# Start and end of two software-pipelined layer stacks written out operation by operation, filler products taken out

### What does this kernel compute?

```python
x = x + gla(norm(x))                       # 4 x 512 x 128 in
x = x + stack(norm(x))                     # six layers, weights Wqkv, Wo, W1, W2
x = x + mamba(norm(x))
out = x + stack(norm(x))                   # the same six layers

def stack(x):
    for l in range(6):
        q, k, v = split(x @ Wqkv[l])       # 16 heads of 64
        q, k = rotary(l2norm(q) * qs[l]), rotary(l2norm(k) * ks[l])
        for each window of 32 rows:        # keys: this window and the one before
            o = softmax(mask(8 * q @ k.T)) @ v
        x = x + o @ Wo[l]                  # token shift included
        h = layernorm(x) @ W1[l] + b1[l]
        a, gate = split(h)
        x = x + (a * gelu(gate)) @ W2[l] + b2[l]
```

### What was edited?

The loop body of every engine stays as it is for the middle steps. For the first and the last few steps of each stack every engine (PE, ACT, DVE, POOL) gets a written-out list with an order of its own. In them the last two projections of the second stack's first step stand ahead of its transposes, the first step's row maximum stands ahead of the rotation of the third step on VectorE, and the last step's `pe_probs_t` stands inside the MLP of the step before. `pe_warm`, 40 products of 512 columns in the last step of each stack, is removed. Each part computes what it did, and the semaphores are the same. The fill and drain lists of the other engines, and the rest of those of PE, are of the same kind and are left out here, as are the removed `on(...)` lines, which the kernel above shows.

```diff
-        def pe_warm(s, products):
-
-            last = STACKS[stack_of(s)][1] - 1
-            if s == last:
-                PE.wait_ge(S["v_ev"], 2 * last + 2)
-                pe_busy(products, bank[0])
...
         def pe_probs_t(s, g):
 
-            if g == 0:
-                pe_warm(s, 12)
             probs_bank(s, g)
             PE.wait_ge(S["pn_done"], 2 * s + g + 1)
...
             PE.wait_ge(w2_in[layer % 2], 32 * (layer // 2 + 1))
-            pe_warm(s, 6)
             PE.wait_ge(S["hidden_done"], 3 * s + 3)
...
         def pe_stack(k):
             (first, end), on = STACKS[k], steps_of(k)
             if k == 0:
...
+                pe_qk_t(first, 0)
+                pe_proj(first + 1, 2)
+                pe_proj(first + 1, 3)
+                pe_qk_t(first, 1)
+                pe_qk_t(first, 2)
+                pe_qk_t(first, 3)
+                pe_proj(first + 1, 4)
+                pe_scores(first, 0)
+                pe_scores(first, 1)
...
+                pe_down(end - 3)
+                pe_pv(end - 2, 0)
+                pe_pv(end - 2, 1)
+                pe_pv(end - 2, 2)
+                pe_pv(end - 2, 3)
+                pe_wo(end - 2, 0)
+                pe_wo(end - 2, 1)
+                pe_center(end - 2)
+                pe_var(end - 2)
+                pe_probs_t(end - 1, 0)
+                pe_gate(end - 2)
+                pe_up(end - 2)
+                pe_probs_t(end - 1, 1)
+                pe_down(end - 2)
+                pe_pv(end - 1, 0)
+                pe_pv(end - 1, 1)
+                pe_pv(end - 1, 2)
+                pe_pv(end - 1, 3)
+                pe_wo(end - 1, 0)
+                pe_wo(end - 1, 1)
+                pe_center(end - 1)
+                pe_var(end - 1)
+                pe_gate(end - 1)
+                pe_up(end - 1)
+                pe_down(end - 1)
             else:
...
+                pe_proj(first, 0)
+                pe_proj(first, 1)
+                pe_proj(first, 2)
+                pe_proj(first, 3)
+                pe_proj(first, 4)
+                pe_proj(first, 5)
+                pe_proj(first + 1, 0)
+                pe_proj(first + 1, 1)
+                pe_proj(first + 1, 2)
+                pe_qk_t(first, 0)
+                pe_proj(first + 1, 3)
+                pe_qk_t(first, 1)
+                pe_qk_t(first, 2)
+                pe_qk_t(first, 3)
+                pe_proj(first + 1, 4)
+                pe_scores(first, 0)
+                pe_scores(first, 1)
+                pe_proj(first + 1, 5)
+                pe_proj(first + 2, 0)
+                pe_shift(first)
+                pe_qk_t(first + 1, 0)
+                pe_proj(first + 2, 1)
+                pe_qk_t(first + 1, 1)
+                pe_qk_t(first + 1, 2)
+                pe_proj(first + 2, 2)
+                pe_qk_t(first + 1, 3)
+                pe_probs_t(first, 0)
+                pe_probs_t(first, 1)
+                pe_proj(first + 2, 3)
+                pe_pv(first, 0)
+                pe_pv(first, 1)
+                pe_pv(first, 2)
+                pe_pv(first, 3)
+                pe_wo(first, 0)
+                pe_wo(first, 1)
+                pe_scores(first + 1, 0)
+                pe_scores(first + 1, 1)
+                pe_center(first)
+                pe_qk_t(first + 2, 0)
+                pe_var(first)
+                for step in range(first + 2, end - 2):
...
+                pe_probs_t(end - 2, 0)
+                pe_probs_t(end - 2, 1)
+                pe_down(end - 3)
+                pe_scores(end - 1, 1)
+                pe_pv(end - 2, 0)
+                pe_pv(end - 2, 1)
+                pe_pv(end - 2, 2)
+                pe_pv(end - 2, 3)
+                pe_shift(end - 1)
+                pe_wo(end - 2, 0)
+                pe_wo(end - 2, 1)
+                pe_center(end - 2)
+                pe_var(end - 2)
+                pe_probs_t(end - 1, 0)
+                pe_gate(end - 2)
+                pe_up(end - 2)
+                pe_probs_t(end - 1, 1)
+                pe_down(end - 2)
+                pe_pv(end - 1, 0)
+                pe_pv(end - 1, 1)
+                pe_pv(end - 1, 2)
+                pe_pv(end - 1, 3)
+                pe_wo(end - 1, 0)
+                pe_wo(end - 1, 1)
+                pe_center(end - 1)
+                pe_var(end - 1)
+                pe_gate(end - 1)
+                pe_up(end - 1)
+                pe_down(end - 1)
...
         def dve_stack(k):
             (first, end), on = STACKS[k], steps_of(k)
             if k == 0:
...
+                dve_rnorm(first + 1)
+                dve_max(first)
+                dve_sub(first)
+                dve_den(first)
+                dve_rotate(first + 2, 0)
...
```

More of the change, by code:

```diff
@@ L606, in pe_stack @@
             if k == 0:
[L607 to L632, removed]
-            else:
[L634 to L660, removed]
@@ new lines, in pe_stack @@
+                pe_scores(first + 1, 0)
+                pe_probs_t(first, 1)
+                pe_scores(first + 1, 1)
+                pe_proj(first + 2, 4)
+                pe_pv(first, 0)
+                pe_proj(first + 2, 5)
+                pe_proj(first + 3, 0)
+                pe_proj(first + 3, 1)
+                pe_pv(first, 1)
+                pe_pv(first, 2)
+                for step in range(first + 3, end - 2):
+                    pe_qk_t(step - 1, 0)
+                    pe_pv(step - 3, 3)
+                    pe_qk_t(step - 1, 1)
+                    pe_qk_t(step - 1, 2)
+                    pe_wo(step - 3, 0)
+                    pe_wo(step - 3, 1)
+                    pe_proj(step, 2)
+                    pe_qk_t(step - 1, 3)
+                    pe_center(step - 3)
+                    pe_proj(step, 3)
+                    pe_var(step - 3)
+                    pe_scores(step - 1, 0)
+                    pe_proj(step, 4)
+                    pe_gate(step - 3)
+                    pe_up(step - 3)
+                    pe_probs_t(step - 2, 0)
+                    pe_scores(step - 1, 1)
+                    pe_down(step - 3)
+                    pe_probs_t(step - 2, 1)
+                    pe_proj(step, 5)
+                    pe_pv(step - 2, 0)
+                    pe_proj(step + 1, 0)
+                    pe_proj(step + 1, 1)
+                    pe_pv(step - 2, 1)
+                    pe_pv(step - 2, 2)
@@ new lines, in act_stack @@
+                act_xs(first)
+                act_xs(first + 1)
+                act_square(first, 0)
+                act_square(first, 1)
+                act_mask(first)
+                act_square(first, 2)
+                act_square(first, 3)
+                act_rseed(first)
+                act_v(first, 0)
+                act_v(first, 1)
+                act_square(first + 1, 0)
+                act_square(first + 1, 1)
+                act_square(first + 1, 2)
+                act_qk_t(first, 0)
@@ new lines, in act_stack @@
+                act_mask(first + 1)
+                act_square(first + 2, 2)
+                act_qk_t(first + 1, 3)
+                act_probs_t(first, 0)
+                act_square(first + 2, 3)
+                act_probs_t(first, 1)
+                act_rseed(first + 2)
+                for step in range(first + 1, end - 3):
+                    act_xs(step + 2)
+                    act_v(step + 1, 0)
+                    act_v(step + 1, 1)
+                    act_square(step + 2, 0)
+                    act_square(step + 2, 1)
+                    act_exp(step)
+                    act_qk_t(step + 1, 0)
+                    act_out_t(step - 1, 0)
+                    act_qk_t(step + 1, 1)
+                    act_out_t(step - 1, 1)
+                    act_mask(step + 1)
+                    act_qk_t(step + 1, 2)
+                    act_square(step + 2, 2)
+                    act_center(step - 1)
+                    act_qk_t(step + 1, 3)
+                    act_rstd(step - 1)
+                    act_square(step + 2, 3)
+                    act_gelu_table(step - 1)
+                    act_gelu(step - 1)
+                    act_exp_table(step - 1)
+                    act_probs_t(step, 0)
+                    act_rseed(step + 2)
+                    act_probs_t(step, 1)
@@ new lines, in dve_stack @@
+                dve_tables(first)
+                dve_tables(first + 1)
+                dve_rotate(first, 0)
+                dve_rotate(first, 1)
+                dve_sumsq(first, 0)
+                dve_sumsq(first, 1)
+                dve_sumsq(first, 2)
+                dve_sumsq(first, 3)
+                dve_rotate(first, 2)
+                dve_rmax(first)
+                dve_rotate(first, 3)
+                dve_rnorm(first)
+                dve_sumsq(first + 1, 0)
+                dve_rotate(first + 1, 0)
@@ new lines, in dve_stack @@
+                dve_den(first + 1)
+                dve_sumsq(first + 3, 0)
+                dve_third(first)
+                dve_rotate(first + 3, 1)
+                dve_mid(first)
```

(116 more changed lines are left out.)

632 lines of the change are left out of this document (561 added, 71 removed).

### Where does the old version spend its time?

The page is one execution under the profiler, slowest core; times in us unless marked ns, Lnnn a source line. Parts: engine busy times, 40 slices in busy tenths (PEclk is TensorE's granted clock), DMA queues, the critical chain, the costliest instruction groups (busy, mean ns, idle before and its releaser), DMA issues. The chain is left out here.

```text
span 987.6 us, 35775 instructions; the slowest of 8 cores (974.5 to 987.6 us)
## 1 busy us (share of the span) xinstructions
PE 875.2 (89%) x14594; PEld 653.3 (66%) x14606; DVE 740.0 (75%) x1256; ACT 671.5 (68%) x1237; POOL 631.3 (64%) x544
## 2 busy tenths in 40 slices
PE   8768999999899999998799776698999999999987
PEld 3337788777777878787554223476777777777775
DVE  4679999998899899985325995666876886787652
ACT  3337888888788888887327652367677777767863
POOL 1288688787687778685401772567777777677530
PEclk9889999999999999999899999699999999999999
DMA  7423333433434424434110000234444343442320
GB/s 232 129 64 77 99 88 90 121 93 95 104 88 106 112 72 117 117 70 127 39 44 0 1 0 0 50 81 101 108 116 105 88 108 104 104 105 68 86 67 12
DMA packets 61065, 83.68 MB, mean 85 GB/s; under 512 B 14820, under 2 KB 32104, under 8 KB 60776
## 3 DMA queue, kind: packets, MB, share of 16 engines
q1 hardware_dynamic: 60904, 81.40, 32.5%
HBM read 37.11 MB, written 0.20 MB: 38 GB/s over the span
## 5 line engine op out<-in xcount | busy, mean ns | idle before, releaser
L854 DVE TENSOR_TENSOR rot_products<-psum,rot_scaled 128x1024 f32<-128x1024 f32 x168 | 203.5, 1211 | 58.3 <-issue 34.0
L1026 POOL TENSOR_TENSOR qk_rows<-rot_products 128x512 f32<-128x512 f32 x168 | 215.0, 1284 | 48.9 <-DVE rot_products L854 48.8
L1034 POOL TENSOR_TENSOR qk_rows<-qk_rows,rnorm 128x512 f32<-128x512 f32 x168 | 173.3, 1058 | 48.1 <-DVE rnorm L881 48.1
L460 PE MATMUL psum<-wqkv_hi,xs_hi 128*128 128x512 f32 x252 | 119.6, 474 | 23.4 <-DVE rot_products L854 10.6
L695 ACT ACTIVATE squares<-psum 128x512 f32<-128x512 f32 x168 | 100.1, 596 | 50.6 <-PE psum L464 46.5
L1015 POOL TENSOR_TENSOR probs<-probs,rden 128x512 f32<-128x512 f32 x84 | 95.7, 1149 | 43.9 <-DVE rden L906 43.9
L551 PEld LDWEIGHTS psum<-probs_t,v_pairs 64*64 64x64 f32 x5376 | 89.2, 134 | 46.1 <-issue 46.1
L487 PE MATMUL psum<-ident,qk_rows 128*128 128x128 f32 x672 | 101.9, 286 | 16.4 <-POOL qk_rows L1034 14.2
L861 DVE TENSOR_REDUCE sumsq<-squares 128x8 f32<-128x512 f32 x168 | 112.4, 677 | 0.8
L551 PE MATMUL psum<-probs_t,v_pairs 64*64 64x32 f32 x5376 | 100.2, 220 | 12.3 <-issue 6.3
L464 PE MATMUL psum<-wqkv_hi,xs_lo 128*128 128x512 f32 x252 | 102.8, 408 | 0.1
(11 more groups left out here) (155 smaller groups left out, 1730.0 us busy)
## 6 DMA issues: line engine op xcount, KB each, us to landing
v_pairs<-v_rows SPq DMA_DIRECT2D x672, 64.0 KB, 2.0
wqkv_staged<-in_Wqkv SPq DMA_DIRECT2D x36, 512.0 KB, 4.3
wo<-in_Wo SPq DMA_DIRECT2D x12, 512.0 KB, 5.3
w<-in_W SPq DMA_DIRECT2D x12, 341.0 KB, 4.1
w<-in_W SPq DMA_DIRECT2D x12, 128.0 KB
mb_bc_pick<-in_mb_bc_pick SPq DMA_DIRECT2D x1, 1024.0 KB, 4.8
qk_scale<-in_qk_scale SPq DMA_DIRECT2D x1, 768.0 KB, 13.0
gla_v_w<-in_gla_v_w SPq DMA_DIRECT2D x1, 512.0 KB, 6.4
```

What stands on the lines that cost most here:

```text
L460: PE.matmul(bank_c, xh, hi, start=True, stop=False)
L854: V.tensor_tensor(m["mm"][:, c % 2, :, :].rearrange("p a (h e) -> p a h e", e=DH), ps, cos_sin, ALU.mult)\
L1026: G.tensor_tensor(m["qk"][:, s % 2, c * CH:(c + 1) * CH].rearrange(half, a=2, e=DH // 2), cos, sin[:, :, ::-1, :], ALU.add).then_inc(S["ad ...
L1034: G.tensor_tensor(part, part, m["rn"][:, s % 2, HC * c:HC * c + HC].unsqueeze(2).to_broadcast([P, HC, DH]), ALU.mult).then_inc(S["rot_done ...
```

### How fast was the old version?

| what | value |
|---|---|
| time, median of 3 runs | 998.43 us |
| lowest and highest run | 997.57 and 1028.9 us |
| profiled execution | 989.44 us, span of its slowest core 987.6 us |
| spans of the eight cores | 974.5 to 987.6 us |
| PE busy | 875.2 us, 89% of the span |
| DVE busy | 740.0 us, 75% |
| ACT busy | 671.5 us, 68% |
| POOL busy | 631.3 us, 64% |

### What happened to the run time?

New time over old: 0.9895, so faster.

The changed kernel takes 988.44 us (median of 4 runs, 983.85 to 1037.78) where the kernel before takes 998.0 us in the same comparison; the ratio is 0.9895, with a 95% interval of 0.9846 to 0.9944. So it is 1.05% faster, 10.5 us (5.6 to 15.4). In the changed kernel's highest run the four cores of one die (a half of the chip, cores 0 to 3 or 4 to 7) were granted only 0.79 to 0.80 of the clock, and the ratio leaves out such slow runs of both kernels. The profiled execution took 989.37 us, and its slowest core has a span of 987.6 us, the very span of the profile before. The profile's list of cores tells why two equal spans can stand beside a ratio of 0.99.

What follows compares the result with a forecast made beforehand. TensorE bounds the body of both stacks, a chain of one or two steps the fills and drains. Gains of 7 + 4 + 6.5 + 7 less 4 for the clock give 20.5 us, so 978 us, range 967 to 991.

Steps and rivals of the forecast that it cites:

- Second stack's fill: Projections written ahead of the transposes fill TensorE's 4.17 us wait for GpSimd; second step starts some 8 us earlier, 7 us gained.
- First stack's fill: Start of the first stack: projections already stand well, the 4.00 us hole stays in part; the earlier row maximum gives 4 us.
- First stack's drain: Last two steps of the first stack: about 7 us gained in the second stack's way, 2 us taken back for the clock.
- filler overran its waits: Second stack's last steps: filler products took longer than the waits they filled, so removing them gives 1 us.
- Second stack's drain: End of the second stack: 6.5 us gained by early transposed probabilities, work moved and filler removed; 2 us taken back for the clock.
- the lost clock: Both drains: without filler more of the chain runs at the lower clock level, 2 us taken back in each.
- Work moved out of its chain: Second stack's drain, step before the last: it gains 2 us by work moved out of its chain.
- The early transposed probabilities: Second stack's last step: with its transposed probabilities done early, the product with v begins about 3.5 us sooner.
- case for a slower kernel: No order shortens most waits; half clock costs 3 to 4 us a drain: 1003 us; chance 0.04 for slower by over 2%.
- delayed warm start of what follows: After a drain: last steps at half clock without filler delay the warm start of the next work; no separate size given.

### Why was the prediction right in its range and wrong in one term?

The forecast was 978 us, a gain of 20.5 us, with a range of 967 to 991; the kernel measured 988.44 us, a ratio of 0.9895, half the forecast gain. **The main cause of the gain**, the largest part and the only one that a run isolated, is the new order at the start of the second stack, above all that the second step's projections fill TensorE's hole there: with that fill's lists alone in the kernel before, the ratio was 0.9936 (6.4 us), and the stage fell from 113.0 to 104.3 us in the changed kernel. **The main cause of the missing half** is the second stack's drain, which got 5.3 us longer, 51.5 to 56.8 us, where 4.5 us less had been forecast. That one term is off by 9.8 us, about the whole distance between the forecast of 20.5 and the measured 10.5 us; the time lies in the range because the range was wide enough for it. The forecast gave 0.50 to a gain of over 2% and 0.46 to one within 2%, and the latter came.

- **Second stack's fill, forecast -7 us, measured -8.7.** The step held: the transposes waited 4.17 us for GpSimd with the next work queued behind them. The fill goes with the start of the second step: it begins 17.9 us after the first before, 14.2 us with its first three projections put back behind the transposes, and 10.2 us in the changed kernel, and the fill takes 113.0, 107.9 and 104.3 us. The first step's scores begin 24.6, 23.7 and 20.4 us after the stack's first projection. So three projections on TensorE alone are worth 3.6 us of the 8.7; what the rest of the new lists, of all four engines, shares in the other 5.1 was not taken apart.
- **First stack's fill, forecast -4 us, measured about -4** on the two cores that kept the upper clock level there (106.7 and 105.3 us for 110.2). The forecast named the earlier row maximum, and the trace agrees in part: counted from the stack's start on core 1 it began after 23.2 us instead of 26.8, and the first product with v after 35.1 instead of 41.6. Its scores, too, came 1.2 us earlier, and TensorE's clock stood at half for 3.4 us of this fill instead of 13.7 on that core. None of it was isolated by a run.
- **First stack's drain, forecast -7 and 2 back for the clock, measured -6.2.** The size is near, the reason isn't shown. With the filler alone taken out of the kernel before, this drain fell from 51.8 to 49.3 us in the mean, with cores from 47.2 to 56.4 us and from 47.5 to 52.0. Its last step went from 16.0 to 14.4 us, as much as a pause of TensorE inside the product with v that is gone from it (1.3 to 1.9 us on all eight cores), so that filler overran its waits there is not shown. In the changed kernel nearly all of the gain lies in the step before the last, 19.4 to 13.9 us in the mean; no run took the new order of this drain alone.
- **Second stack's drain, forecast -6.5 and 2 back, measured +5.3: the step that failed.** Two parts of it were wrong. The first is the clock. I priced the filler as 1 us of overrun and the lost clock as 2 us. With the filler alone taken out of the kernel before, the last step grew from 16.7 to 20.2 us; with all of it but the 12 products ahead of the transposed probabilities put back into the changed kernel, the last step shrank from a median of 18.6 to 13.2 us, the step before it grew by 1.7, and the drain went from 56.8 to 51.8. In the changed kernel's last step TensorE's clock was at half for 7 to 19 us on every core, and with that filler on none. Core 5 without filler against core 2 with it: the output projection, up to the next product, 4.44 us against 2.63, the gate product to the down product 3.95 against 2.63, and from the start of the product with v to the output projection 5.41 against 3.09. Of this last difference a pause of 1.89 us is the most, and it isn't shown to be the clock's: over the last three steps these pauses sum to 2.1 us in the mean without filler and 1.3 with it, so of the filler's 5.0 us about 4 are left for the clock, by this estimate. The second is that I took every reordering as a gain. "Work moved out of its chain" was forecast at 2 us for the step before the last; what was moved forward landed in the chain of the step before that. The scores of the following step, one projection more and a wait for the scores' row maximum stood ahead of its product with v, so its middle sum (the residual stream after attention) came 14.6 us after the preceding down product instead of 11.1, and its spacing went from 18.7 to 23.2 us. With the old order of this drain on all four engines, 18.7 us returned on all eight cores.
- **The early transposed probabilities, forecast 3.5 us, gave 2.3**, and only with filler behind them: in the otherwise old order, with equal filler from the product with v on and none ahead of these transposes, the last step took 14.4 us against 16.7 in the kernel before. The step before it took 16.9 against 15.9 us in the mean, so the two together gained 1.5 us. With the rest of the new order beside them the last step was 13.2.
- **Not in the forecast: +1.4 us between the stacks.** The stage took 104.0 us on the two cores whose clock was up at the end of the first stack, and 106.7 to 107.0 on the six where it was at half; the kernel before had 104.0 on four cores and 105.6 or 105.7 on the other four. Ten filler products at the first stack's end took 4.37 us at half clock on core 5, against 2.32 us at the upper level on core 6 of the kernel before. Taking the filler alone out did not bring it (104.7 us for 104.8), so it is no sure cost of the change. The prediction had it only in its case for a slower kernel, as a delayed warm start of what follows.

The strongest case for a slower kernel, 3 to 4 us a drain by half clock, was near for the second stack (about 4 us) and wrong for the first; it did not turn the result because the two fills gained about 13 us.

On the clock, the Trainium skill says under "TensorE: Matmul & The Clock Gate", Part 1, that the array runs at half rate by default and that activity lifts it. The traces agree: an output projection of 16 products took 3.75 us in the last step without filler, where the granted clock was at 1.2 GHz, and 1.95 us behind filler, where it was at 2.4 GHz. The same part names a limiter that takes a whole die to 13/16 of the clock, 0.8125, once three of its cores run dense matmuls. The 0.81 of the windows agrees with the number; the extent does not, as cores 2 and 3 were held at 0.81 while cores 0 and 1 of the same die stayed at 1.00. The measurement decides: here it came by pairs of cores, and it ended at 177 us while the body of the stack went on.

### What carries over to other kernels?

In a fill, find the first long wait of the limiting engine and look at what is queued behind it: here independent projections of the next step stood behind a 4.17 us wait. Putting three of them ahead of it was worth 3.6 us, as it both started the second step earlier and cleared the way for the first step's scores. In a drain, the steps are one chain each, so work of a later step may be moved forward only where it doesn't stand ahead of a link of an earlier one: list for every engine what stands between two links, as a moved part can block on one engine (TensorE's scores) or on another (ScalarE's exponential ahead of the root of the variance). Judge filler per place and by a run: here 12 products ahead of the second stack's last transposes cost 2.6 us, and 28 later in the same step saved 5.0 us of the second drain and 0.7 of the first. And read such a run by all steps around the place, as a pause of 1 to 2 us can move from one step to the next when instructions are added or removed.

### What was not expected of the hardware?

- At the granted clock of 0.81 a TensorE-bound step took 18.6 us instead of 17.2. It lasted 160 us on six cores of the changed kernel's profiled execution and 9 to 12 us in that of the kernel before. Fill and body of the first stack together were about 9 us longer by it in the changed kernel (113.0 against 106.0 and 294.7 against 292.2 us, six cores against two), nearly the size of the whole effect studied here.
- PE stood for 0.5 to 2.7 us in the middle of long runs of small products without a wait that the profile shows ("issue"), as ahead of the 30 products at 969.13 us in the last step of the changed kernel, core 5, with and without filler. The traces also hold the 16 KB packets of the queue that the profile calls instruction, 118 a core in the kernel before and 117 in the changed one. Of the pauses over 0.5 us inside the product with v, all 20 in the kernel before and all 35 in the changed one, over all cores, have such a packet started between 2.5 us ahead of the pause and its end; at 969.13 it started at 966.45 us and took 1.25 us. By chance about half would. So the loading of instructions is the nearest reading, and it would fit that the pause changes its step when the filler is taken out; it wasn't tried, and the cause stays open.
